# An attention block over 16 batches: five batches in the loop's body, three turns

### Which function is being tuned?

```python
N = H * W                                   # 1024
xt = x.reshape(B, C, N).transpose(0, 2, 1)
qkv = (xt @ W_qkv + b_qkv).reshape(B, N, N_HEADS, 3 * D_K)
q, k, v = jnp.split(qkv, 3, axis=-1)
attn = jnp.einsum('bihd,bjhd->bhij', q, k) * SCALE
attn = jax.nn.softmax(attn, axis=-1)
res = jnp.einsum('bhij,bjhd->bihd', attn, v).reshape(B, N, N_HEADS * D_K)
res = res @ W_out + b_out + xt
...
y = jnp.mean(x, axis=(2, 3))
y = relu6(jnp.einsum('rc,bc->br', w_guide, y))
y = jnp.einsum('cr,br->bc', w_fuse, y)
inv_std = jax.lax.rsqrt(bn_var + BN_EPS)
y = relu6((y - bn_mean) * inv_std * bn_gamma + bn_beta)
return x + y[:, :, None, None]
```

### What does the change do?

On each of the five engines the loop of 15 turns over the batches becomes a loop of 3 turns with five batches written out in its body. The batch number, a loop register before, is now five times the loop register plus a constant. The instructions of a batch and their order stay.

```diff
+ROUND = 5
...
-            with sp.Fori(0, BATCH - 1) as b:
-                attention(b, FIRST, STEPS, True)
-                seam(b)
-                attention(b + 1, 0, FIRST, True)
+            with sp.Fori(0, (BATCH - 1) // ROUND) as r:
+                for b in (r * ROUND + i for i in range(ROUND)):
+                    attention(b, FIRST, STEPS, True)
+                    seam(b)
+                    attention(b + 1, 0, FIRST, True)
...
-            with pe.Fori(0, BATCH - 1) as b:
-                steady(b)
-                attention(b, FIRST, STEPS, True, True)
-                seam(b, b + 1, True)
-                attention(b + 1, 0, FIRST, True, True)
+            with pe.Fori(0, (BATCH - 1) // ROUND) as r:
+                for b in (r * ROUND + i for i in range(ROUND)):
+                    steady(b)
+                    attention(b, FIRST, STEPS, True, True)
+                    seam(b, b + 1, True)
+                    attention(b + 1, 0, FIRST, True, True)
```

More of the change, by code:

```diff
@@ L631, in _ @@
             attention(0, 0, FIRST)
[L632 to L635, removed]
+            with pool.Fori(0, (BATCH - 1) // ROUND) as r:
+                for b in (r * ROUND + i for i in range(ROUND)):
+                    attention(b, FIRST, STEPS)
+                    end(b, True)
+                    attention(b + 1, 0, FIRST)
             attention(BATCH - 1, FIRST, STEPS)
@@ L852, in _ @@
             attention(0, 0, FIRST, False, True)
-            with act.Fori(0, BATCH - 1) as b:
-                attention(b, FIRST, STEPS, True, True)
-                seam(b, b + 1, True)
-                attention(b + 1, 0, FIRST, True, True)
+            with act.Fori(0, (BATCH - 1) // ROUND) as r:
+                for b in (r * ROUND + i for i in range(ROUND)):
+                    attention(b, FIRST, STEPS, True, True)
+                    seam(b, b + 1, True)
+                    attention(b + 1, 0, FIRST, True, True)
             attention(BATCH - 1, FIRST, STEPS, True, False)
@@ L1083, in _ @@
             attention(0, 0, FIRST, False, True)
[L1084 to L1087, removed]
+            with dve.Fori(0, (BATCH - 1) // ROUND) as r:
+                for b in (r * ROUND + i for i in range(ROUND)):
+                    attention(b, FIRST, STEPS, True, True)
+                    seam(b, b + 1, True)
+                    attention(b + 1, 0, FIRST, True, True)
             attention(BATCH - 1, FIRST, STEPS, True, False)
```

### Where does the old version spend its time?

How to read it: one execution, slowest core, us unless ns; L and a number is a source line. 1 busy time by engine, 2 the same in 40 slices (tenths; PEclk the granted TensorE clock), 3 DMA queues, 4 the chain that set the end, 5 groups by cost and what they waited for, 6 DMA issues and landing times.

```text
span 4427.7 us, 79717 instructions
## 1 busy us (share of the span) xinstructions
PE 4145.1 (94%) x17448; PEld 3209.7 (72%) x17448; DVE 3515.9 (79%) x6100; ACT 3158.4 (71%) x5897; POOL 3164.0 (71%) x2504
## 2 busy tenths in 40 slices
PE   7999999999999999999999999999999998999997
PEld 5777776777767777777777777777777776777775
DVE  5878878789787887878878788787888877788786
ACT  4767767678676786767867677676777767777676
POOL 3867867678676785767867678676786767768676
PEclk9999999999999999999999999999999999999998
DMA  3223223232232322323223232222323223232231
GB/s 97 77 63 89 61 56 90 64 90 59 61 89 59 93 60 65 85 68 90 59 74 76 61 94 63 79 68 63 88 62 88 66 61 85 62 93 61 58 90 49
DMA packets 243790, 322.81 MB, mean 73 GB/s; under 512 B 107952, under 2 KB 109488, under 8 KB 243248
## 3 DMA queue, kind: packets, MB, share of 16 engines
q1 hardware_dynamic: 203312, 218.24, 21.1%
q10 hardware_dynamic: 39936, 98.60, 6.8%
HBM read 113.26 MB, written 34.60 MB: 33 GB/s over the span
## 4 chain that ended last, share of the span: by engine, by line
PE 62%; DMA 15%; issue 7%; DVE 6%; ACT 3%; SPq 2%; POOL 2%; ACTq 0%; DVEq 0%; POOLq 0%
PE ps_p L1149 11%; PE ps_p L1181 9%; PE ps_s L1211 7%; PE ps_s L1212 7%; PE ps_o L1225 7%; PE ps_o L1230 7%; DMA k_twice<-q_both 6%; PE ps_p L1128 6%; PE ps_s L1168 6%; DMA q_both<-qk_low 3%; DMA den_sp<-side 3%; DMA rcp_dram<-rcp_sp 2%; DVE top_half L928 1%; DVE ps_t L983 1%; ACT p_raw L781 1%
## 5 line engine op out<-in xcount | busy, mean ns | idle before, releaser
L581 POOL TENSOR_TENSOR p_lo<-p_raw,p_hi 128x512 fp32r<-128x512 f32 x1792 | 2286.8, 1291 | 710.8 <-ACT p_raw L781 684.0
L928 DVE TENSOR_REDUCE top_half<-ps_p 128x1 f32<-128x512 f32 x2048 | 1398.9, 686 | 411.0 <-PE ps_p L1181 405.8
L767 ACT ACTIVATE p_hi<-ps_s 128x512 fp32r<-128x512 f32 x2048 | 1222.6, 597 | 587.0 <-PE ps_s L1212 536.1
L983 DVE TENSOR_TENSOR ps_t<-ps_t,p_raw 128x512 f32<-128x512 f32 x1536 | 1061.8, 691 | 92.6 <-ACT p_raw L781 87.9
L781 ACT ACTIVATE p_raw<-ps_s 128x512 f32<-128x512 f32 x1792 | 1071.5, 598 | 3.9 <-DVE ps_t L983 3.9
L1181 PE MATMUL ps_p<-k_twice,q_both 128*128 128x512 f32 x2048 | 838.4, 413 | 167.5 <-DMA q_both<-qk_low 106.9
L1211 PE MATMUL ps_s<-q_both,k_twice 128*128 128x512 f32 x2048 | 825.8, 403 | 55.8 <-issue 21.6
L1230 PE MATMUL ps_o<-p_lo,vv 128*128 128x512 f32 x2048 | 815.8, 398 | 2.2 <-POOL p_lo L581 2.2
L1225 PE MATMUL ps_o<-p_hi,vv 128*128 128x512 f32 x2048 | 817.7, 399 | 0.0
L1212 PE MATMUL ps_s<-q_shift,k_low 65*128 65x512 f32 x2048 | 815.7, 398 | 0.0
L1181 PEld LDWEIGHTS ps_p<-k_twice,q_both 128*128 128x128 f32 x2048 | 388.4, 190 | 387.3 <-issue 138.3
(11 more groups left out here) (109 smaller groups left out, 5340.2 us busy)
## 6 DMA issues: line engine op xcount, KB each, us to landing
k_twice<-q_both SPq DMA_DIRECT2D x512, 128.0 KB, 2.6
k_low<-qk_low SPq DMA_DIRECT2D x256, 128.0 KB, 2.6
q_both<-qk_low SPq DMA_DIRECT2D x256, 128.0 KB, 2.2
q_shift<-q_both SPq DMA_DIRECT2D x256, 128.0 KB
side<-rcp_dram SPq DMA_DIRECT2D x256, 128.0 KB, 3.5
acc<-in_x_dram ACTq DMA_DIRECT2D x64, 512.0 KB, 5.8
out_dram<-acc ACTq DMA_DIRECT2D x64, 512.0 KB, 2.9
gate_w<-in_x_dram ACTq DMA_DIRECT2D x75, 256.0 KB, 2.7
```

The source lines that it names most:

```text
L581: nc.gpsimd.tensor_tensor(out=p_lo[:, g % LO_BUFS, :], in0=p_raw[:, g % RAW_BUFS, :], in1=p_hi[:, g % HI_BUFS, :].bitcast(F32), op=ALU.sub ...
L767: nc.scalar.activation(p_hi[:, g % HI_BUFS, :], ps_s[:, g % SCORE_BANKS, :], ACT.Exp, scale=SCALE).then_inc(p_hi_done, 1)
L928: nc.vector.tensor_reduce(out=top_half[:, 4 * half + block, kh:kh + 1], in_=side_bank(("max", h, i)), op=ALU.max, axis=AX_X).then_inc(max_ ...
L983: nc.vector.tensor_tensor(out=p_sum[:, :] if kt == KT - 1 else ps_t[:, :], in0=ps_t[:, :], in1=p_raw[:, g % RAW_BUFS, :], op=ALU.add).then ...
```

### How long did it take before?

| what | value |
|---|---|
| median of 3 runs | 4437.0 us (4431.46 to 4441.01) |
| the profiled execution's own time | 4429.48 us |
| its span | 4427.7 us |
| mean granted TensorE clock | 0.981 |
| PE matmuls busy | 4145.1 us, 94% (17448) |
| DVE busy | 3515.9 us, 79% (6100) |
| ACT busy | 3158.4 us, 71% (5897) |
| POOL busy | 3164.0 us, 71% (2504) |
| chain that ended last | PE 62%; DMA 15%; issue 7%; DVE 6%; ACT 3% |
| DMA queues of kind instruction | 355 packets, 2.91 MB and 187 packets, 3.06 MB |

### What was expected?

PE was taken to bound the kernel where the loops turn. Twelve fewer jumps back gave 18.5 us (PE's hole), 21.6 us (lost matmuls) or 34 us (DVE's hole); 23 us was taken, so 4414 us, between 4400 and 4430.

### Faster or slower?

The edit saved 0.7% of the run time.

With five batches in the body the kernel takes 4400.9 us (4397.07 to 4415.14, 6 runs) against 4437.0 us before: 36 us less, ratio 0.993 with a 95% interval of 0.9913 to 0.9947. The two profiled executions differ by 29.2 us (spans 4427.7 and 4398.5 us); the traces can account for that part. A part of the 36 us can be TensorE's granted clock. Runs of one and the same kernel differ mostly by it: the kernel before took 4452.3 us at a mean clock of 0.976 and 4419.7 us at 0.984, both on one chip, which is 4.1 us for each 0.001. The six runs with five batches in the body had 0.982 in the mean. The 29 runs of the kernel before that were made later, with nearly the same median (4436.3 us), had 0.980. So by estimate about 8 of the 36 us go with the clock.

The account below looks back on a forecast made before the run.

Parts of the forecast that it names:

- the sum: At the loop's turns: 12 jumps back go, worth 18.5, 21.6 or 34 us by three counts; 23 us less was taken.
- That a jump back stops an engine, and that 12 of 14 stops go: At loop turns: instructions don't arrive for 1.5 us (PE) to 3.4 us (DVE); 2 jumps back in place of 14.
- That the end pays PE's 1.54 us a turn: At each turn, PE's own hole on the chain of waits costs the end 1.54 us; twelve times is 18.5 us.
- the two sums of the prediction: At the 12 turns that go: 18.5 us from 1.54 us each, or 21.6 us from eight lost matmuls each.
- That no transfer changes: Across the batches: no matmul, transfer or wait between engines changes; straight code in the same order, without such holes.
- The rival, one more register instruction for each wait (4465 us): On DVE's queue: a step of 0.15 us may take 0.2 us, adding 51 us over 256 half heads; slower: chance 0.08.

### Why was the prediction right, and where its sum was short?

The prediction was that the kernel gets faster by 23 us, to 4414 us, within 4400 to 4430. It took 4400.9 us, 36 us less (ratio 0.993, interval 0.9913 to 0.9947): the direction held, the time lies at the low edge of the range, and the sum was short by 13 us. About 8 of the 36 us go with a better granted clock in the runs of the change (an estimate: 0.982 against 0.980, at 4.1 us for each 0.001), which the sum had no term for. That the time still lies inside the range, by 0.9 us, is in part luck: the sum left out about 20 us less between the batches and about 10 us more in other steps, and the second takes half of the first away again.

**The main cause.** The longer body takes away two costs of the loop's short code, of about the same size in the traces: the stops of the instruction streams at 12 of 14 jumps back (20.4 us), and a meeting of PE's instruction fetch with the copy of k between two batches, in 12 of 14 batches. The stretch between two batches became shorter by 1.39 us, 19.5 us in all, of which up to 8.5 us are 5 stretches of 3.4 us at half clock that no longer follow PE's wait. About 10 us come back in other steps, mostly because the fetch now meets copies there, and the spans differ by 29.2 us. The stop at a turn is shown by the traces and by the kernels with only some loops lengthened, the meeting by a kernel in which the code was only shifted; that the shorter wait spares the half clock is not shown.

**That a jump back stops an engine, and that 12 of 14 stops go: right.** PE's waits with no releaser fell from 14 (21.6 us) to 2 (3.4 us), DVE's from 14 (47.7 us) to 2 (6.6 us). After the branch of DVE's loop its sequencer executes nothing for 3.9 us. A packet of instructions starts 1.0 to 1.2 us behind each of DVE's 14 branches, and 1.0 to 1.6 us behind each of PE's. By the section "Instruction fetch mechanics" of "Runtime: NRT & Kernel Launch" in the Trainium skill, a taken branch to code outside the window that is held waits for the fetch of that code; these packets agree.

**That the end pays PE's 1.54 us a turn: right as a number, wrong as to whose it is.** The 12 steps round a turn went from 22.40 to 20.94 us in the mean of 14 batches, 20.4 us in all. That lies between the two sums of the prediction, 18.5 us from PE's wait and 21.6 us from eight matmuls lost at a turn; it took 23 us, a little above both. But PE's stop isn't a price by itself. With PE's loop alone lengthened, PE's 12 stops became 12 waits of 1.8 us for DVE's low half of q and k, 21.7 us in all, and the steps round a turn took 23.1 us, though 0.6 us of that can be the clock. With all other loops lengthened PE's own 14 stops stayed (20.3 us) and the kernel gained 7.5 us. PE, DVE, POOL and ACT reach their jumps within 2.6 us of each other, so a stop taken from one uncovers that of the next. With the loops of PE and DVE lengthened together the ratio was 0.9939 (0.9916 to 0.9961), nearly the whole gain; about 9 of its 30 us go with the clock by the same estimate, and at the turns PE then waited for ACT, 0.8 us each.

**That no transfer changes: wrong, and this is the missing term.** No transfer of data was added or taken away, but one became faster. Before, each turn executes the same instructions at the same places of the code, and so PE's next 16 KB of instructions were fetched in the middle of the copy of k in each of 14 batches. The second half of the copy took 3.47 us. With five batches in the body the block begins at another place in each, and it met the copy in 2 of 14; the copy took 2.70 us in the mean, PE's wait behind it 2.40 us in place of 3.33, and the stretch between batches 37.10 us in place of 38.49. The clock fell to 1.2 GHz behind that wait 14 times before and 9 times after. A kernel with all 14 jumps, in which 64 instructions ahead of the loop only moved the places of the blocks, took 0.9954 of the time before (0.9936 to 0.9973): copy 2.58 us, wait 2.69 us, that stretch 37.31 us, the turns unchanged at 22.3 us. That shows the meeting as the cause of the slow copy and of the longer wait. About 7 of its 17 us go with the clock of its runs (an estimate, from 0.9838 against 0.9822), so the place of the code alone is shown for about 10 us.

With five batches in the body the same cost also appeared elsewhere. PE's block met another copy of k in 6 of the 14 batches, once at each of two places of the new body. Those copies took 4.7 to 5.6 us in place of 2.8 to 3.9, and they are most of the 10 us given back.

The section "Instruction fetch mechanics" of "Runtime: NRT & Kernel Launch" in the Trainium skill also says that the cost of crossing such a block is mostly hidden. Between two batches PE's stream doesn't stop at it, but a transfer beside it becomes slower by about 1 us and PE waits for that transfer. Behind a turn it isn't hidden: with the code shifted by 128 instructions PE stopped a second time there, 1.1 us in the mean at 13 of 14 turns.

**The rival, one more register instruction for each wait (4465 us): it didn't come.** The executed instructions fell from 79717 to 79009. Its price was also too high by its own figures: a step of DVE's queue that grows from 0.15 to 0.2 us adds 0.05 us, which for 256 half heads is 13 us and not 51.

**What stays open.** The gain isn't in proportion to the jumps: with three batches in the body, 10 jumps fewer, the ratio was 0.9969 (0.9952 to 0.9987), 14 us, where 30 us was forecast. The places of the blocks differ there too (the copy of k between two batches was met in 4 of 14), but its trace, set beside the one before, doesn't explain the shortfall. The clock had no part in that ratio, 0.9809 in its runs against 0.9812. And a body of all 15 batches, with constants in place of register arithmetic, took 0.9806 of the time before (0.9784 to 0.9828), 84.5 us less; whether less register work or fewer fetches gave the 49 us beyond the change wasn't tried apart. Nor was it tried whether a shorter wait of PE keeps the clock up, or whether the runs with a better clock had it by chance.

### What carries over to other kernels?

Where every engine runs a loop with a long body, count the waits with no releaser and compare them with the jumps back: if the numbers agree, that is what a longer body can give, but only if the loops of all engines that stop together are lengthened. Don't sum the stops of the engines; take the one that sets the end, and ask which one stands behind it. And when code changes its length or place, look at transfers on the path that take longer than their like in every turn: an instruction block may land in them, and a few instructions ahead of the loop can move it. Look again afterwards, since the block may land in the next transfer. And beside a gain of some tenths of a per cent, compare the mean granted clock of the runs: here 0.001 of it was worth 4.1 us.

### What did the runs show of the hardware?

- From a branch back to the sequencer's next instruction, in the trace of the kernel before: DVE 3.6 to 4.3 us, POOL 3.1 to 3.8 us, ACT 2.6 to 3.0 us. SP paid 0.24 us with a body of one batch and 2.7 us with a body of five: with the short body no packet of instructions starts in the 4 us behind its branches that were looked at, and with the long one a packet starts 1.2 us behind. PE's sequencer stops for 3.4 to 4.0 us, but its array stands still for only 1.5 us in the mean, since matmuls issued ahead fill the first 2.4 us.
- Shifting PE's loop by 64 instructions made the kernel 17 us faster, by 128 instructions 10 us slower (ratios 0.9954, and 1.0016 with an interval that touches 1.0).
- The granted clock fell to 1.2 GHz for 3.4 us shortly after PE had stood still between two batches: in 53 of 60 cases with a wait of 3 us or more, in 20 of 54 with one under 2.6 us (ten traces). In the trace before, the way from a batch's last step to the next one's first took 38.6 us in the mean of the 12 cases with one such stretch, and 36.7 us in the single case without.
- Also there, PE's instruction packet met the second half of the copy of k between two batches in all 14 cases. The 7 that met at most 2 packets of ACT's queue took 3.16 us in the mean, the 7 that ran on into 74 or more of them 3.79 us.
- In the trace before, the copies of the low half of q that met neither PE's instruction packets nor the load and store packets of ACT's queue landed after 2.20 us in the mean (175 copies). Those that met only PE's instruction packets took 3.20 us (34), those that met only the packets of ACT's queue 3.4 us (31), and those that met both 5.6 us (16).
